# A gate between latent attention and feed-forward, split into two halves of four batches

## The edit

The gate's tiles are handled in two halves of four batches. The first half's abs and exp, ln, VectorE work and output matmuls stand inside slot 8 of latent attention (`first`, i = 8), while batch 6 is being projected; its output goes to bank 2. `bring`, `turn` and `shifted` of unit 0 stand in slot 9. The second half's abs, exp and ln follow the last latent slot on ScalarE; its VectorE work, output matmuls (bank 6) and bias stand at the end of slot 0 of the units (`opening`). The two columns with A_log and dt_log move to the front of `gate_z`. TensorE starts unit 0 when all eight batches are projected.

```diff
+GATE_BANKS = (2, 6)
+        gate_cols = [slice(0, 2 + NB // 2 * T), slice(2 + NB // 2 * T, 2 + NB * T)]
 # ScalarE
+            def gate_exp(half):
+                cols = gate_cols[half]
+                act.wait_ge(g_pre, (half + 1) * NB // 2)
+                act.activation(gate_e[:, cols], gate_z[:, cols], ACT.Abs).then_inc(g_a, 1)
+                act.wait_ge(g_a, 3 * half + 1)
+                act.activation(gate_e[:, cols], gate_e[:, cols], ACT.Exp, scale=-1.0).then_inc(g_a, 1)
+            def gate_log(half):
+                cols = gate_cols[half]
+                act.wait_ge(g_a, 3 * half + 2)
+                act.activation(gate_e[:, cols], gate_e[:, cols], ACT.Ln, bias=1.0).then_inc(g_a, 1)
             def latent(i, par, new, mid, old, ahead):
...
+                if first:
+                    gate_exp(0)
                 if mid:
                     probs(0)
                     probs(1)
+                if last_two and not first:
+                    bring(0, 0)
                 if old:
                     act.wait_ge(a_x1T, i - 1)
                     act.copy(x1T[:, par, NB - 1:], bank[:, 1, 0:T]).then_inc(a_x1Te, 1)
+                    if first:
+                        gate_log(0)
+                    elif last_two:
+                        shifted(0, 0)
...
             slots(act, NB, 3, latent)
-            act.wait_ge(g_pre, NB)
-            act.activation(gate_e[:], gate_z[:], ACT.Abs).then_inc(g_a, 1)
...
+            gate_exp(1)
+            gate_log(1)
-            bring(0, 0)
-            shifted(0, 0)
 # VectorE
+            def gate(half):
+                cols, rows = gate_cols[half], slice(NB // 2 * half, NB // 2 * (half + 1))
+                dve.wait_ge(g_a, 3 * half + 1)
+                link(dve.tensor_scalar(gate_z[:, cols], gate_z[:, cols], 0.0, None, ALU.max))
+                dve.wait_ge(g_a, 3 * half + 3)
+                link(dve.tensor_tensor(gate_z[:, cols], gate_z[:, cols], gate_e[:, cols], ALU.add))
+                dt = gate_z[:, 1:2]
+                if half == 0:
...
+                    dve.tensor_scalar(decay[:], decay[:], small[:, 1:2], None, ALU.mult)
+                drive = gate_e[:, 2 + NB // 2 * T * half:2 + NB // 2 * T * (half + 1)]
+                flat_u = gate_u[:, rows, :].rearrange("p b t -> p (b t)")
+                link(dve.scalar_tensor_tensor(out=drive, in0=gate_zb[:, rows, :].rearrange("p b t -> p (b t)"), scalar=dt,
+                                              in1=flat_u, op0=ALU.mult, op1=ALU.mult))
+                link(dve.tensor_tensor_scan(flat_u, decay[:, rows, :].rearrange("p b t -> p (b t)"), drive, 0.0,
+                                            ALU.mult, ALU.add))
+                dve.tensor_tensor(gate_c[:, rows, :], gate_c[:, rows, :], gate_u[:, rows, :], ALU.mult).then_inc(g_y, 1)
+            def gate_out(half):
+                dve.wait_ge(g_out, half + 1)
+                dve.tensor_tensor(X[:, 4 * half:4 * half + 4, :], heads_of(bank[:, GATE_BANKS[half], :], 4, D),
+                                  bo2[:].unsqueeze(1).to_broadcast([P, 4, D]), ALU.add).then_inc(x_ready, NB // 2)
             def latent(i, par, new, mid, old, ahead):
...
                     maxima(1, a_s, a_mx, a_sub, 2 * i + 1)
+                if first:
+                    gate(0)
+                    gate_out(0)
                 if mid:
                     j = value(dve, i - 1)
                     dve.wait_ge(a_o, i)
...
             def slot(i, par, new, score, mid, old, ahead):
...
                 if score:
                     normalise(1)
+                if opening:
+                    gate(1)
+                    gate_out(1)
 # TensorE
+            def gate_out(half):
+                pe.wait_ge(g_y, half + 1)
+                for b in range(4):
+                    ins = pe.matmul(bank[:, GATE_BANKS[half], b * D:(b + 1) * D], gate_c[:, 4 * half + b, :], wo2[:],
+                                    start=True, stop=True)
+                ins.then_inc(g_out, 1)
             def latent(i, par, new, mid, old, ahead):
...
                     all_scores(0)
+                if last_two and not first:
+                    turn(0, 0)
                 if old:
...
                 if new:
                     all_scores(1)
+                if first:
+                    gate_out(0)
                 if mid:
                     pe.wait_ge(a_zTe, two)
...
             def slot(i, par, new, score, mid, old, ahead):
+                opening, third = (isinstance(i, int) and i == n for n in (0, 2))
                 i = value(pe, i)
+                if third:
+                    pe.wait_ge(x_ready, NB)
...
                     narrow()
+                if opening:
+                    gate_out(1)
-            pe.wait_ge(x_ready, NB)
-            turn(0, 0)
+            pe.wait_ge(g_pre, NB)
             slots(pe, UNITS, 4, slot)
```

More of the change, by code:

```diff
@@ L193, in program @@
         gate_z = sb("gate_z", [SN, NB * T + 2])
-        gate_zb = gate_z[:, 0:NB * T].rearrange("p (b t) -> p b t", t=T)
+        gate_zb = gate_z[:, 2:].rearrange("p (b t) -> p b t", t=T)
+        gate_cols = [slice(0, 2 + NB // 2 * T), slice(2 + NB // 2 * T, 2 + NB * T)]
         gate_e = sb("gate_e", [SN, NB * T + 2])
@@ L497, in _ @@
             sp.dma_start(bo2[:], over_rows(A["L0_cond2_bo"], D)).then_inc(in_gate, 16)
-            sp.dma_start(gate_z[:, NB * T:NB * T + 1], column("L0_cond2_A_log")).then_inc(in_gate, 16)
-            sp.dma_start(gate_z[:, NB * T + 1:NB * T + 2], column("L0_cond2_dt_log")).then_inc(in_gate, 16)
+            sp.dma_start(gate_z[:, 0:1], column("L0_cond2_A_log")).then_inc(in_gate, 16)
+            sp.dma_start(gate_z[:, 1:2], column("L0_cond2_dt_log")).then_inc(in_gate, 16)
             for src, dst in (("L0_ffn_ln_g", ln_g), ("L0_ffn_ln_b", ln_b)):
@@ L849, in _, with bring, shifted @@
             place_rests_x(1, 2 * T + 2)
+            def bring(unit, par):
+                act.wait_ge(x_ready, unit + 1)
+                act.copy(xs[:, par, :], one(X, place(act, unit)[0])).then_inc(xs_ready, 1)
+            def shifted(unit, par):
+                act.wait_ge(xT_ready, unit + 1)
+                act.copy(xsT[0:64, par, :], bank[0:64, 4, 0:T])
+                act.copy(xsT[64:128, par, 1:T], bank[64:128, 4, 0:T - 1]).then_inc(xsT_ready, 1)
+            def gate_exp(half):
[8 more added lines that the diff above has]
+                act.activation(gate_e[:, cols], gate_e[:, cols], ACT.Ln, bias=1.0).then_inc(g_a, 1)
             def latent(i, par, new, mid, old, ahead):
+                last_two = isinstance(i, int) and i >= NB
+                first = last_two and i == NB
                 i = value(act, i)
@@ L1243, in maxima, with link @@
                                   mx[:, n, :].unsqueeze(2).to_broadcast([P, 8, T]), ALU.subtract).then_inc(done_sub, 1)
+            last = [0]
+            def link(ins):
+                last[0] += 1
+                ins.then_inc(g_v, 1)
+                dve.wait_ge(g_v, last[0])
+            def gate(half):
[6 more added lines that the diff above has]
+                if half == 0:
+                    link(dve.tensor_scalar(small[:, 0:1], gate_z[:, 0:1], dt, None, ALU.mult))
+                    link(dve.tensor_scalar(small[:, 1:2], small[:, 0:1], -1.0, 1.0, ALU.mult, ALU.add))
+                    dve.tensor_scalar(decay[:], decay[:], small[:, 1:2], None, ALU.mult)
[10 more added lines that the diff above has]
+                                  bo2[:].unsqueeze(1).to_broadcast([P, 4, D]), ALU.add).then_inc(x_ready, NB // 2)
             def latent(i, par, new, mid, old, ahead):
+                first = isinstance(i, int) and i == NB
                 i = value(dve, i)
@@ L1283, in _ @@
             slots(dve, NB, 3, latent)
[L1286 to L1312, removed]
             def slot(i, par, new, score, mid, old, ahead):
+                opening = isinstance(i, int) and i == 0
                 i = value(dve, i)
@@ L1588, in scores, with turn @@
                 ins.then_inc(done, 1)
+            def turn(unit, par):
+                pe.wait_ge(xs_ready, unit + 1)
+                pe.transpose(bank[:, 4, 0:T], xs[:, par, :], eye[:]).then_inc(xT_ready, 1)
+            def gate_out(half):
[4 more added lines that the diff above has]
+                ins.then_inc(g_out, 1)
             def latent(i, par, new, mid, old, ahead):
+                last_two = isinstance(i, int) and i >= NB
+                first = last_two and i == NB
                 later = not isinstance(i, int) or i >= 3
```

## The computation

```python
x = x + latent_attention(rnn(x, cond))         # x: (8, 128, 128)
# the gate, N = 64 states, on x with the condition as its convolution weights:
proj = conv(x) @ Wp + bp                       # (8, 128, 2 * 64)
B_t, C_t = softplus(proj[..., :64]), tanh(proj[..., 64:])
u = x @ Ws + bs
dt = softplus(dt_log);  decay = 1.0 - dt * softplus(A_log)
state = decay * state + dt * B_t * u           # over the 128 tokens of each batch
y = (C_t * state) @ Wo + bo
# then 6 layers on y, which is shifted by one token in half of its channels
y = local_attention(shift_tokens(y)) + y
y = ffn(shift_tokens(y)) + y
out = x + y
```

## Where the time went without the edit

| what | us |
|---|---|
| profiled execution | 2922.38 |
| its span | 2920.2 |
| last `gate_c` of the latent slots ends | 1927.74 |
| first activation over all eight batches of the gate starts (L905) | 1927.77 |
| first matmul of unit 0 starts (L1718) | 1945.63 |
| GpSimd's first work in unit 0 starts (L717) | 1949.78 |
| VectorE's five wide operations of the gate (L1295, L1297, L1303, L1305, L1307), each | 0.69, 1.22, 1.27, 2.28, 1.22 |
| output matmuls of the gate (L1689), all eight | 3.78 |

### Its profile

How to read it: one execution, slowest core, us unless ns; L and a number is a source line. 1 busy time by engine, 2 the same in 40 slices (tenths; PEclk the granted TensorE clock), 3 DMA queues, 4 the chain that set the end, 5 groups by cost and what they waited for, 6 DMA issues and landing times.

```text
span 2920.2 us, 51256 instructions
## 1 busy us (share of the span) xinstructions
PE 2677.8 (92%) x12721; PEld 1510.0 (52%) x12721; DVE 2643.7 (91%) x7086; ACT 1986.0 (68%) x4426; POOL 2213.5 (76%) x2416
## 2 busy tenths in 40 slices
PE   5999999999999999999999997868999999999997
PEld 2444444444444444444444445646666766667665
DVE  3999999999999999999999996648999999999996
ACT  2666666666666666666666663448888888888886
POOL 5777777777777777777777772029999999999994
PEclk9999999999999999999999999989999999999998
DMA  5343433334333333434333343000010101000000
GB/s 140 75 80 77 80 79 80 80 74 81 77 80 79 80 80 74 82 75 80 79 80 80 74 81 110 1 1 1 1 42 0 42 0 42 0 23 18 0 0 8
DMA packets 368013, 163.07 MB, mean 56 GB/s; under 512 B 285158, under 2 KB 298220, under 8 KB 367212
## 3 DMA queue, kind: packets, MB, share of 16 engines
q1 hardware_dynamic: 367980, 162.65, 25.9%
HBM read 156.81 MB, written 5.80 MB: 56 GB/s over the span
## 4 chain that ended last, share of the span: by engine, by line
DVE 49%; issue 19%; POOL 16%; PE 9%; ACT 3%; DMA 1%; POOLq 1%; SPq 1%; DVEq 0%; ACTq 0%
DVE bank L1116 15%; DVE bank L1112 9%; POOL qk L717 8%; PE bank L1495 4%; DVE sq L1085 3%; DVE bank L1085 3%; POOL rs L726 3%; DVE fix_trace L1182 3%; POOL qk L732 2%; DVE sq L1174 2%; ACT qkv_w L801 2%; DVE qT L1094 1%; POOL rs L725 1%; DVE q_seq L1085 1%; DVE bank L1195 1%
## 5 line engine op out<-in xcount | busy, mean ns | idle before, releaser
L646 POOL TENSOR_TENSOR qkv_w<-b,offset 128x512 f32<-128x512 f32 x258 | 269.1, 1043 | 356.6 <-ACT b L793 346.3
L1112 DVE TENSOR_REDUCE bank<-qkv_w 128x4 f32<-128x1536 f32 x256 | 449.4, 1755 | 51.3 <-ACT qkv_w L815 33.9
L1116 DVE TENSOR_REDUCE bank<-bank 128x4 f32<-128x1536 f32 x256 | 438.7, 1760 | 2.4
L793 ACT ACTIVATE b<-bank,offset 128x512 f32<-128x512 f32 x258 | 177.3, 687 | 348.7 <-PE bank L1481 348.7
L1476 PE MATMUL bank<-diag_x,w_part 128*128 128x512 f32 x1032 | 386.7, 496 | 12.4 <-DMA diag_x<-diag_ring 12.4
L653 POOL TENSOR_TENSOR diag_h<-eye,part 128x512 fp32r<-128x512 f32 x384 | 388.5, 1039 | 0.0
L726 POOL TENSOR_TENSOR rs<-rs,halfs 128x8 f32<-128x8 f32 x192 | 366.1, 1907 | 16.0
L1476 PE MATMUL bank<-diag_h,w_part 128*128 128x512 f32 x1024 | 342.7, 456 | 32.2 <-DVE bank L1106 32.2
L1481 PE MATMUL bank<-kT,wx 128*128 128x512 f32 x516 | 290.0, 644 | 74.0 <-DVE bank L1116 74.0
L815 ACT COPY qkv_w<-bank 128x512 f32<-128x512 f32 x258 | 219.5, 851 | 160.8 <-PE bank L1476 160.8
L1718 PE MATMUL bank<-qkv_w,xsT 128*128 (+1 forms) x576 | 309.5, 620 | 10.0 <-DVE rot_s L1331 7.7
(11 more groups left out here) (236 smaller groups left out, 6307.8 us busy)
## 6 DMA issues: line engine op xcount, KB each, us to landing
diag_x<-diag_ring SPq DMA_DIRECT2D x259, 512.0 KB, 6.3
qkv_w<-in_L_ffn_Wqkv SPq DMA_DIRECT2D x6, 1536.0 KB
diag_ring<-X SPq DMA_DIRECT2D x264, 4.0 KB, 5.3
diag_ring<-o_fin SPq DMA_DIRECT2D x8, 512.0 KB, 7.9
o_w<-in_L_ffn_Wo SPq DMA_DIRECT2D x6, 512.0 KB
w<-in_L_ffn_W SPq DMA_DIRECT2D x6, 341.0 KB
b<-in_L_ffn_b SPq DMA_DIRECT2D x6, 341.0 KB
w<-in_L_ffn_W SPq DMA_DIRECT2D x6, 128.0 KB
```

Source lines behind the costliest of these rows:

```text
L646: pool.tensor_tensor(adds[:, rows, :, 1], src, offset[:, 0:1].unsqueeze(2).to_broadcast([P, 4, D]), ALU.add)
L1112: return dve.tensor_reduce(minus_h[half][:, :, D - 1], chain[:, rows, :], AX_X, ALU.add)
L1116: return dve.tensor_reduce(pre[:, 4 * half:4 * half + 4], links_h[half], mybir.AxisListType.XY, ALU.add)
```

## Timing with the edit

New time over old: 0.9963, so close to no change.

The changed kernel takes 2910.46 us (median of seven runs, 2908.87 to 2913.32); the kernel before takes 2921.12 in the same comparison (seven runs, 2920.51 to 2923.88). The ratio is 0.9963, 95% interval 0.9954 to 0.9973: 10.7 us less, between 7.9 and 13.4. The median of three runs that the prediction started from, 2923.66, lay 2.5 us above that of all seven. The profiled execution took 2913.26 us, among the slower of the seven; its span is 2911.5.

What follows compares the result with a forecast made beforehand. The gate was taken as serial before unit 0, with GpSimd's rotary chain setting the pace afterwards; 15.4 us earlier less 2.1 gave a 13.3 gain and 2910.4 us, 2906 to 2915 eight times in ten.

Steps and rivals of the forecast that it cites:

- a gain of 13.3: Whole kernel: net gain in us, 15.4 from the earlier first `square` less 2.1 lost behind it.
- the head start: Before unit 0: first `square` at 1932.4 instead of 1947.78 us, 15.4 earlier.
- what is paid back: Behind slot 0 of the units: 2.1 us taken off the 15.4, for slot 1's delay and VectorE/GpSimd collisions.
- The collisions: VectorE's second-half SBUF work meets GpSimd's: one or two collisions expected, costing 1 to 2 us.
- the delay of slot 1: Second half behind slot 0 holds up slot 1 by about 4 us; 3.4 is slack, 0.6 lost.
- the rest of the way: From unit 0 on GpSimd's back-to-back rotary chain sets the pace; what reaches it earlier should reach the end.
- The way in which slower was thought possible: Shifted VectorE/GpSimd phase persists, one more 1 us collision in each of about 47 remaining slots: 2957; slower 0.04.

## Review

### Why the time came out as predicted, and the gain did not

**The main cause: the gate between the two stages is off the path.** Before, the first matmul of the units started 17.9 us after the last `gate_c` (1927.74 to 1945.63); after, 0.06 us (1928.91 to 1928.97). GpSimd, which runs back to back from unit 0 on and so sets the pace of the first slots, starts 14.45 us earlier, counted from the end of batch 6 in both traces. Of this, 3.7 us are paid back up to GpSimd's first bias addition, because the second half now stands behind slot 0; with that half left out, 0.1. With the second half's VectorE and TensorE work put back in front of unit 0, GpSimd started 7.1 us later than in the changed kernel, and the gain fell from 10.7 us to 6.6, with intervals that barely overlap.

**Where the prediction was right by two errors.** 2910.4 us was forecast and 2910.46 measured, but as a gain of 13.3 from 2923.66; measured side by side it is 10.7 from 2921.12. The gain was put too high by 2.6, and the starting point by 2.5; that they cancel is luck. The times alone do not refute a gain of 13.3, which lies just inside the interval (7.9 to 13.4), and in two other comparisons the kernel before took 2922.79 and 2923.75. The traces do show it too high: 10.75 us are left at the first bias addition, 0.95 less by the head start and 1.6 less by what is paid back.

**The head start: 15.4 predicted, 14.45 measured.** That ln in slot 8 evicts the table and Tanh reloads it was right: two loads of 1.28 stand there, and with neither load in that slot it shortened by 1.1 us at the same clock. The slot grew by 2.2 and not by the 1.6 of the sum (1.28 for the load, 0.3 for the output matmuls). What the sum lacked is TensorE's clock: in this trace it was 0.50 during that slot's convolution, and three kernels with the same slot and a clock of 0.72 to 0.73, as before, grew by 1.6. ScalarE's half activations took 0.63 each, not half of 1.06, and a copy of 0.17 stands ahead of the first `square`. The Trainium skill, on the page "ScalarE: Activation LUTs" (What ACT_TABLE_LOAD costs), gives about 1283 ns for the load, and the trace's 1.28 us agrees. The 2.66 us that the Trainium skill gives there for a whole switch, drain included, are not seen here: the load starts as the activation before it ends (1916.55), and Tanh ends 1.66 us after the load begins (1916.55 to 1918.21), the load and its own 0.36 together.

**The collisions: 1 to 2 us predicted, 1.88 measured.** Beside VectorE's gate GpSimd's operations took 1.16, 1.71, 0.68 and 2.53 us instead of 1.04, 1.27, 0.24 and 1.67. They stayed, with the same durations, when VectorE's part stood there without the output matmuls, and GpSimd then reached slot 1's first addition 1.88 us later than before. What the sum left out is the other side: VectorE pays too. Its addition took 1.41 and its product 1.64 us; with GpSimd at rest they take 0.68 and 0.74. The Trainium skill, on the page "GPSIMD Engine Reference" (1. Specifications), says that GpSimd shares its SBUF interfaces with VectorE and contends with instructions that have two SBUF inputs or run in a two-port mode; addition and product both have two SBUF inputs, and the trace agrees. VectorE's scan and closing product of the gate also have two and kept their 1.22 and 0.68, while the power operation beside them took 2.53 instead of 1.67: which of the two pays differs.

**The step that failed: the delay of slot 1.** It was put at 4 us, against a slack of 3.4 us in front of GpSimd, with 0.6 lost. The delay was 7.4: the rotation ended at 1963.72 before and at 1955.66 after, 8.06 earlier where the head start by the same clock was 15.49. The 3.4 of slack were right, but the sum added the collisions to the 0.6; a GpSimd that collisions make 1.9 us later has 5.3 us of slack, and 4 us would have cost nothing more. Against 7.4 it stood idle for 2.18 us.

Where the 7.4 come from shows in the time from the start of the last projection ahead of the second half to the end of slot 1's first rotation: 6.81 us before, 7.47 with the second half left out, 7.48 with VectorE's five operations alone, 9.87 with the output matmuls alone, 14.23 with both. The largest part is TensorE's wait of 3.93 us, which the output matmuls make: they stand ahead of slot 1's projection in TensorE's program and need VectorE's product. VectorE's half took 5.5 us and not 3.6, 1.6 of it in the two collisions. Behind the wait TensorE still had a granted clock of 0.50, the 1.2 GHz level, to which it had fallen before the wait: the eight output matmuls took 2.07 us (1.16 in slot 8 at 1.00), the projection behind them 2.07, and eight transposes 1.91 (1.04 before). Neither part makes GpSimd wait alone: with VectorE's operations there and the matmuls left out it went into slot 1 without waiting; with the matmuls there and VectorE's operations left out, too, with 0.34 us to spare.

**A term that was put at nothing: the rest of the way.** What reaches GpSimd earlier was to reach the end. Behind the first bias addition the changed kernel's trace loses 3.0 us of it, and the traces of the five other kernels with the first half in slot 8 lose 1.7 to 3.2, all against one trace of the kernel before. In the loop a slot takes 19.46 us, 19.44 before, 1.1 us over 44 slots. The other 1.8 us are lost in the drain, the last slots, in which no unit enters any more; there a power operation of GpSimd took 2.75 us instead of 1.67 (2.75 to 2.77 in all six traces); what makes this shift is open. So the two traces together show a gain of 8.7 us, 1.04 of it from ahead of the change, where the medians of seven runs show 10.7. The way in which slower was thought possible, a shifted phase with a collision of 1 us in every slot, did not come.

### What to carry to other kernels

Work moved from a serial gap to the end of a pipeline's first slot is not free because an engine has slack there: price it as the chain of engines it goes through, each at the speed that it has in that place, and compare that with the slack of the engine that sets the pace. Here 3.4 us of slack would have taken either engine's share and could not take both in a row. Delays do not simply add either: what makes the pacing engine late gives the others slack. A duration halved from a quiet stretch is a lower bound where another engine is busy, and a comparison of gains needs both kernels timed side by side: three runs of the kernel before were 2.5 us off the median of seven.

### What the runs showed of the hardware that was not expected

- Operations of VectorE and GpSimd that meet can both lose: 0.68 to 1.41 and 0.74 to 1.64 us on VectorE while GpSimd's power operation went from 1.67 to 2.53.
- TensorE ran the same eight matmuls in 1.16 us in slot 8, at a granted clock of 1.00, and in 2.07 us behind slot 0, at 0.50. There the clock had fallen before the wait of 3.93 us; without that wait the matmuls took 2.07 us as well, and the clock was back earlier.
- The same instructions of slot 8 ran with a granted clock of 0.72 to 0.73 in some traces and of 0.50 in others, and the slot took 17.3 or 17.9 us.
- With slot 1's first rotation 3 us later and VectorE's work left out, the first slots were shorter than in the kernel before (54.86 us from the first addition to the first bias addition, against 56.51). One small operation of GpSimd that had met a normalisation of VectorE took 0.23 us instead of 1.21: the moment at which two engines meet can be worth a microsecond by itself.
